# Block loop ahead of the weight products, and the last batch's routing from centred rows

### What does this kernel compute?

```python
x = x + _L2_xattn_ref(...)
x = x + _L2_ffn_ref(layernorm(x), ...)     # top 2 of 8 experts per row (silu), one shared expert
x = x + _L3_xattn_ref(ctx, layernorm(x), ...)   # 8 heads of 128
x = x + _L3_ffn_ref(layernorm(x), gate_w, w1, w3, w2)

def _layernorm(x, eps=1e-05):
    m = jnp.mean(x, axis=-1, keepdims=True)
    v = jnp.var(x, axis=-1, keepdims=True)
    return (x - m) / jnp.sqrt(v + eps)

def _L3_ffn_ref(x, gate_w, w1, w3, w2):
    logits = jnp.einsum('btd,de->bte', x, gate_w)
    probs = softmax(logits)
    expert_weights, expert_indices = jax.lax.top_k(probs, 2)
    expert_weights = expert_weights / expert_weights.sum(-1, keepdims=True)
    ...                                    # silu(x w1_e) * (x w3_e) w2_e for the two experts of a row
```

### Which lines change?

Three things are edited. The weight products of all three engines stand behind `blocks(F2)`, in the banks 4 to 6 and 0 of PSUM in place of 4 to 7; the read-back of the third stage's last batch, which lay where the products put their transposed weights, goes to `act_out`. On VectorE the products' low parts are interleaved with the first two `add_results`. For the last batch of the fourth stage, VectorE takes the mean off the rows (`centre`), TensorE transposes these rows, and the logits are multiplied by the inverse deviation in `take_logits`; `normalise` follows `x_high` on ScalarE.

```diff
--- before.py
+++ after.py
@@ -234,7 +234,7 @@
         ys_dram = [nc.dram_tensor(f"ys_dram{r}", [2 * B * S, D], f32, kind="Internal").ap() for r in range(2)]
-        ys_back = [[hhl[:, 0:1024].bitcast(f32), hhl[:, 1024:2048].bitcast(f32), aw[:, 384:1408], vrows[:, 0:1024]],
+        ys_back = [[hhl[:, 0:1024].bitcast(f32), hhl[:, 1024:2048].bitcast(f32), aw[:, 384:1408], None],
                    [shared[:, b * 2 * S:(b + 1) * 2 * S] for b in range(NB)]]
         xb = [shared[:, j * 2 * XR:(j + 1) * 2 * XR].rearrange("p (h c) -> p h c", h=2) for j in range(3)]
@@ -306,7 +306,7 @@
         b_hi, b_lo, b_down, b_yT = sem("b_hi"), sem("b_lo"), sem("b_down"), sem("b_yT")
         yr_ps, yr_done = sem("yr_ps"), sem("yr_done")
-        xw_in = sems("xw_in", 2)
+        xw_in, xc_ready = sem("xw_in"), sem("xc_ready")
         xwT_ps, xwT_done, ab_ps, ab_hi, ab_lo, cols_ps, cols_done = (
             sem("xwT_ps"), sem("xwT_done"), sem("ab_ps"), sem("ab_hi"), sem("ab_lo"), sem("cols_ps"),
@@ -512,6 +512,7 @@
             f.g_banks, f.h_banks, f.y_banks = banks_of(f)
+        AB_BANKS = ((4, 5), (6, 0))
         BLOCK_BANKS, SUM_BANK, BACK_BANK = (2, 3, 5), 6, 4
@@ -773,6 +774,13 @@
                     sp.wait_ge(results_out[j], 16 * 2 * (r + 1) * len(range(j, NBLK, 3)))
                 for b in range(NB):
+                    if ys_back[r][b] is None:
+                        for h in range(2):
+                            t0 = b * TB + 2 * h
+                            sp.dma_start(act_out[h][:].rearrange("p (t n) -> p t n", t=2),
+                                         ys_dram[r].rearrange("(p t k) d -> p t (k d)", p=P, k=2)[:, t0:t0 + 2, :]
+                                         ).then_inc(batch_in[b], 16)
+                        continue
                     sp.dma_start(ys_back[r][b].rearrange("p (t n) -> p t n", t=TB),
                                  ys_dram[r].rearrange("(p t k) d -> p t (k d)", p=P, k=2)[:, tiles(b), :]
@@ -782,7 +790,7 @@
             for r in range(2):
                 sp.dma_start(xwraw[r].rearrange("p (e n) -> p e n", e=4),
-                             xw[r * 4:(r + 1) * 4, :, :].rearrange("e p n -> p e n")).then_inc(xw_in[r], 16)
+                             xw[r * 4:(r + 1) * 4, :, :].rearrange("e p n -> p e n")).then_inc(xw_in, 16)
             sp.wait_ge(parts_out, 16 * len(SPLITS))
             blocks(F2)
@@ -1129,7 +1137,7 @@
                 for j, w in enumerate((ah, bh)):
                     act.wait_ge(ab_ps, 2 * r + j + 1)
-                    a.activation(w[:, r * 512:(r + 1) * 512], bank(4 + 2 * r + j), ACT.Copy,
+                    a.activation(w[:, r * 512:(r + 1) * 512], bank(AB_BANKS[r][j]), ACT.Copy,
                                  scale=1.0 if j else LD ** -0.5).then_inc(ab_hi, 1)
@@ -1374,20 +1382,20 @@
             def ready_for(func):
-                a.activation(act_out[0][:, 0:1], ident[:, 0:1], func)
+                a.activation(xsum[:, 0:1], ident[:, 0:1], func)
             for l in range(3):
                 feed(FFNS[l], attention(l))
             route_exp(F2, 2)
             route_exp(F2, 3)
+            ready_for(ACT.Silu)
+            blocks(F2)
             setup_round(0)
             setup_round(1)
             act.wait_ge(cols_ps, 1)
             a.activation(qcol[:], bank(3)[:, 0:LH], ACT.Copy, scale=LD ** -0.5)
             a.activation(ycol[:], bank(3)[:, LH:LH + 1], ACT.Identity, bias=xc[:, 3 * LH:3 * LH + 1]
                          ).then_inc(cols_done, 1)
-            ready_for(ACT.Silu)
-            blocks(F2)
             ready_for(ACT.Exp)
             normalise(6, 0)
@@ -1396,8 +1404,8 @@
             wide()
             wide_result(3)
+            x_high(7, 3, bank(7))
             normalise(7, 3)
-            x_high(7, 3, bank(7))
             route_exp(F3, 3)
             ready_for(ACT.Silu)
@@ -1449,7 +1457,14 @@
                 ins.then_inc(q_ready, 1)
-            def take_logits(f, b, src):
+            def centre(b):
+
+                dve.wait_ge(mv_ready, NB * 7 + b + 1)
+                for t in range(b * TB, (b + 1) * TB):
+                    ins = v.tensor_scalar(xn[:, t, :], x[:, t, :], mv[:, t, 0:1], None, ALU.subtract)
+                ins.then_inc(xc_ready, 1)
+
+            def take_logits(f, b, src, centred=False):
                 r, c = f.route, tiles(b)
                 dve.wait_ge(lg_ps, NB * r + b + 1)
@@ -1463,7 +1478,12 @@
                     st.link(v.tensor_tensor(lg, lg, bcast(gbias[:], TB, 1), ALU.add))
                 st.link(v.tensor_reduce(lmax[:, c], lg, AX.X, ALU.max))
-                v.tensor_tensor(lsub[:, c, :], lg, bcast(lmax[:, c], NE, 2), ALU.subtract).then_inc(lsub_ready, 1)
+                ins = v.tensor_tensor(lsub[:, c, :], lg, bcast(lmax[:, c], NE, 2), ALU.subtract)
+                if centred:
+                    st.link(ins)
+                    dve.wait_ge(rs_ready, NB * f.index + b + 1)
+                    ins = v.tensor_tensor(lsub[:, c, :], lsub[:, c, :], bcast(rstd[:, c], NE, 2), ALU.mult)
+                ins.then_inc(lsub_ready, 1)
             def last_ranks(b):
@@ -1581,7 +1601,7 @@
                     dve.wait_ge(ab_hi, 2 * r + j + 1)
                     c = slice(r * 512, (r + 1) * 512)
-                    v.scalar_tensor_tensor(lw[:, c], bank(4 + 2 * r + j), 1.0 if j else LD ** -0.5,
+                    v.scalar_tensor_tensor(lw[:, c], bank(AB_BANKS[r][j]), 1.0 if j else LD ** -0.5,
                                            hi[:, c].bitcast(f32), ALU.mult, ALU.subtract).then_inc(ab_lo, 1)
@@ -1937,11 +1957,14 @@
             def add_results(f, b):
-                dve.wait_ge(batch_in[b], 16 * (F0.U + f.sparse + 1))
+                dve.wait_ge(batch_in[b], 16 * (F0.U + f.sparse + 1 + (b == NB - 1)))
                 for k in range(2):
                     for t in range(b * TB, (b + 1) * TB):
                         o = t % TB * 2 * D + k * D
-                        ins = v.scalar_tensor_tensor(x[:, t, :], ys_back[f.sparse][b][:, o:o + D], share[k][:, t:t + 1],
+                        y = ys_back[f.sparse][b]
+                        if y is None:
+                            y, o = act_out[t % TB // 2], o % 512
+                        ins = v.scalar_tensor_tensor(x[:, t, :], y[:, o:o + D], share[k][:, t:t + 1],
                                                      x[:, t, :], ALU.mult, ALU.add)
                     if k == 0:
@@ -1955,12 +1978,13 @@
             for l in range(3):
                 feed(FFNS[l], attention(l))
+            blocks(F2)
             products_low(0)
+            st.link(add_results(F2, 0))
+            x_stats(0)
             products_low(1)
-            blocks(F2)
-            for b in range(2):
-                st.link(add_results(F2, b))
-                x_stats(b)
+            st.link(add_results(F2, 1))
+            x_stats(1)
             x_scale(0)
             x_low(6, 0, xg[0])
@@ -1968,8 +1992,9 @@
             wide()
             add_back(WIDE_NTH, 3, bank(7))
+            centre(3)
             x_low(7, 3, bank(7))
-            take_logits(F3, 3, bank(7))
+            take_logits(F3, 3, bank(7), centred=True)
             last_ranks(3)
             choose(F3, 3)
@@ -2044,25 +2069,26 @@
             def products(r):
-                pe.wait_ge(xw_in[r], 16)
+                pe.wait_ge(xw_in, 16 * 2)
                 for j in range(3):
                     for e in range(4):
                         ins = nc.tensor.transpose(bank(j)[:, e * P:(e + 1) * P],
                                                   xwraw[r][:, e * 512 + j * P:e * 512 + (j + 1) * P], ident[:])
                     ins.then_inc(xwT_ps, 1)
                 pe.wait_ge(xwT_done, 3 * r + 3)
+                if r == 0:
+                    pe.wait_ge(yr_done, NBLK)
                 for e in range(4):
                     c = slice(e * P, (e + 1) * P)
-                    ins = mm(bank(4 + 2 * r)[:, c], xwT[:, c], xwT[:, 512 + e * P:512 + (e + 1) * P],
+                    ins = mm(bank(AB_BANKS[r][0])[:, c], xwT[:, c], xwT[:, 512 + e * P:512 + (e + 1) * P],
                              start=True, stop=True)
                 ins.then_inc(ab_ps, 1)
                 for e in range(4):
                     mm(bank(3)[:, 4 * r + e:4 * r + e + 1], xwT[:, 512 + e * P:512 + (e + 1) * P],
                        xc[:, 4 * r + e:4 * r + e + 1], start=True, stop=True)
-                second = use7(ab_lo, 4) if r else bank(5)
                 for e in range(4):
                     c = slice(e * P, (e + 1) * P)
-                    ins = mm(second[:, c], xwT[:, 1024 + e * P:1024 + (e + 1) * P],
+                    ins = mm(bank(AB_BANKS[r][1])[:, c], xwT[:, 1024 + e * P:1024 + (e + 1) * P],
                              xwraw[r][:, e * 512 + 3 * P:e * 512 + 4 * P], start=True, stop=True)
                 ins.then_inc(ab_ps, 1)
@@ -2490,7 +2516,7 @@
                 feed(FFNS[l], attention(l))
             pe.wait_ge(med_lo, 1)
```

(14 more changed lines are left out.)

### What does the profiler show before the change?

The page is one execution under the profiler, slowest core; times in us unless marked ns, Lnnn a source line. Parts: engine busy times, 40 slices in busy tenths (PEclk is TensorE's granted clock), DMA queues, the critical chain, the costliest instruction groups (busy, mean ns, idle before and its releaser), DMA issues. The chain is left out here.

```text
span 1481.1 us, 24418 instructions
## 1 busy us (share of the span) xinstructions
PE 1274.2 (86%) x7846; PEld 1102.0 (74%) x7846; DVE 1030.5 (70%) x2300; ACT 832.8 (56%) x1716; POOL 579.4 (39%) x946
## 2 busy tenths in 40 slices
PE   4899898899999999989858993789999999936993
PEld 3788676787888888778747892678888788826993
DVE  4776689797766666867754664777777777744775
ACT  3456776666555555555535772566666666623562
POOL 7333622313075565112550453322544344431443
PEclk7899999999999999989978996999999999967997
DMA  4221141149455554011033997900000000017994
GB/s 114 69 58 45 41 161 63 33 106 184 71 194 196 195 200 167 23 50 44 21 94 126 322 342 153 167 1 1 1 12 5 1 15 1 12 39 265 382 390 150
DMA packets 97582, 167.18 MB, mean 113 GB/s; under 512 B 12849, under 2 KB 65003, under 8 KB 91695
## 3 DMA queue, kind: packets, MB, share of 16 engines
q1 hardware_dynamic: 92463, 157.13, 36.1%
q0 software_dynamic: 4992, 8.48, 1.6%
HBM read 104.21 MB, written 52.33 MB: 106 GB/s over the span
## 5 line engine op out<-in xcount | busy, mean ns | idle before, releaser
L1064 POOL TENSOR_SCALAR shared<-shared,xrd 128x589 f32<-128x589 f32 x128 | 98.2, 767 | 216.6 <-DVE xrd L1851 216.1
L1989 PE MATMUL psum<-xh,wl 128*128 128x512 f32 (+1 forms) x424 | 163.4, 385 | 5.7 <-ACT act_out L1221 2.4
L1747 DVE TENSOR_TENSOR hhl<-psum,hhl 128x512 fp32r<-128x512 f32 x208 | 141.9, 684 | 32.9 <-ACT hhl L1233 29.7
L1990 PE MATMUL psum<-xl,wh 128*128 128x512 f32 (+1 forms) x432 | 161.6, 374 | 0.3 <-issue 0.3
L1991 PE MATMUL psum<-xh,wh 128*128 128x512 f32 (+1 forms) x432 | 161.8, 375 | 0.0
L1743 DVE TENSOR_TENSOR psum<-act_out,psum 128x512 f32<-128x512 f32 x128 | 88.9, 696 | 84.2 <-PE psum L1991 75.0
L1297 ACT ACTIVATE hhl<-psum 128x512 fp32r<-128x512 f32 (+1 forms) x160 | 95.3, 595 | 91.2 <-PE psum L2379 88.8
L1221 ACT ACTIVATE act_out<-psum 128x512 f32<-128x512 f32 x128 | 76.5, 598 | 117.9 <-PE psum L1991 117.5
L1856 DVE TENSOR_TENSOR hhl<-psum,hhl 128x512 fp32r<-128x512 f32 (+1 forms) x160 | 109.8, 687 | 28.4 <-ACT hhl L1297 26.1
L1233 ACT ACTIVATE hhl<-psum 128x512 fp32r<-128x512 f32 x208 | 123.2, 593 | 2.2 <-DVE psum L1743 2.1
L1289 ACT ACTIVATE shared<-psum,xnm 128x589 f32<-128x589 f32 x128 | 96.2, 751 | 32.8 <-DVE xnm L1845 31.3
(11 more groups left out here) (381 smaller groups left out, 3967.6 us busy)
## 6 DMA issues: line engine op xcount, KB each, us to landing
xs_dram<-aw SPq DMA_DIRECT2D x4, 4615.0 KB
parts_dram<-shared SPq DMA_DIRECT2D x8, 1536.0 KB, 6.5
wh<-parts_dram SPq DMA_DIRECT2D x24, 512.0 KB
wl<-parts_dram SPq DMA_DIRECT2D x23, 512.0 KB
parts_dram<-shared SPq DMA_DIRECT2D x9, 1024.0 KB, 5.2
ab<-parts_dram SPq DMA_DIRECT2D x8, 1024.0 KB
wh<-parts_dram SPq DMA_DIRECT2D x8, 1024.0 KB
kb<-parts_dram SPq DMA_DIRECT2D x14, 512.0 KB
```

The lines of the kernel that those rows point to most:

```text
L1064: g.tensor_scalar(xprob[m % XS], xprob[m % XS], xrd[:, z], 1.0, ALU.mult, ALU.mult).then_inc(x_norm, 1)
L1747: v.tensor_tensor(hl[k % 4], h_bank(f, k), hh[k % 4].bitcast(f32), ALU.subtract).then_inc(f.h_ready, 1)
L1989: mm(dst, ll, rh, start=start, stop=False)
L1990: mm(dst, lh, rl, start=False, stop=False)
```

### How fast was the old version?

| what | value |
|---|---|
| timed runs | median 1469.68 us, 1468.7 to 1470.14 |
| profiled execution, its own time | 1482.8 us |
| its span in the profile | 1481.1 us |
| TensorE (PE) busy | 1274.2 us, 86% |
| VectorE (DVE) busy | 1030.5 us, 70% |
| ScalarE (ACT) busy | 832.8 us, 56% |
| GpSimd (POOL) busy | 579.4 us, 39% |
| mean granted TensorE clock | 0.946 of full speed |
| granted clock, 791 to 803 us | 0.98 |
| granted clock, 803 to 811 us | 0.60 |
| granted clock, 896 to 914 us | 0.56, with TensorE idle |
| granted clock, 1305 to 1320 us | 0.59 |

### Faster or slower?

Faster: a run takes 1.0% less time than it did.

The changed kernel takes 1454.43 us, the median of four timed runs (1452.74 to 1455.7), against 1469.19 us before. The ratio is 0.9898, with a 95% interval of 0.9881 to 0.9915: 14.8 us or 1.0% faster. Timed again later, beside nine more runs of the kernel before (1467.62 us), it took 1454.39 us, which is 13.2 us less; the ratio, with its interval, is 0.9900 (0.9882 to 0.9918), or 12.0 to 17.3 us.

What follows compares the result with a forecast made beforehand. It took both changed stretches as bound by what stands in order before TensorE's work, not by that work. Gains of 9.6 and 3.4 us, 13.0 off 1469.7, gave 1456.7; it predicted 1456.5 us, range 1452.5 to 1462.

Steps and rivals of the forecast that it cites:

- The wait ahead of the first block: Third stage's first block: about 12.4 us of weight products leave the path, VectorE's shares limit the gain to about 9.6 us.
- The products are free in the gap: Behind the third stage's blocks: the products fit into TensorE's 19.03 us idle time, even at some 15 us partly lower-clocked.
- Nothing lost: Gap behind the third stage's blocks: the moved products cost nothing there and win nothing.
- VectorE's four low parts: Gap behind the third stage's blocks: these lie in VectorE's waits for the read-back and for the transposes.
- The last batch: Fourth stage's last routing: centred rows' transposes start 3.85 us earlier, the extra multiplication costs about 0.4, net 3.4 us.
- The sum: Whole kernel: 9.6 + 3.4 = 13.0 us off 1469.7, which gives 1456.7 us.
- The way to a slower kernel: Gap: lower-clock products overrun by 13 us or more, delaying attention entry, some 1474 us; slower by over 0.2% had 0.03.

### Why was the prediction right?

It gave 1456.7 us by its sum and 1456.5 as its forecast, with a range of 1452.5 to 1462; 1454.4 us were measured, twice, 14.8 and 13.2 us under the kernel before as timed beside it. The main cause of the measured gain is the order: with the blocks put ahead of the weight products, and nothing else, the kernel took 1457.8 us against 1467.7 before, 9.9 of some 13 us.

- **The wait ahead of the first block.** It was said that the products hold the first block back, that 12.4 us of them leave the front, and that only 9.6 come back, since VectorE still computes the routes' shares (the weights with which the experts' results are later added) ahead of the block's low part. In the traces the first low part came 14.64 us after the last transposes of the third stage's dense part before the change and 4.85 us after it, 9.79 us less. With the shares moved behind the blocks as well it came after 2.31 us, and that kernel took 1451.2 us against 1454.4 beside it. So the step was right in its size and in its reason. What it left out is a part of the 12.4 us: the block's own transposes moved by 11.43 us (from 12.88 to 1.45 us after the dense part's last), and 0.90 us more could come back between them and the low part. In the old order the transposes took 0.69 us in place of 0.41, and ScalarE loaded a function table (1.28 us from 802.98) before it could make the high part at 804.39; in the new order that load runs at 774.76, ahead of the dense part's last transposes.
- **The products are free in the gap.** It was said that behind the blocks they fit into TensorE's 19.03 us of idle time, even if part of them ran at the lower clock and took 15 us. They ran from 871.41 to 883.40, 12.0 us, all at the granted clock of 1.00, and left 7.11 us of idle time. With the products left out altogether the kernel took 1454.7 us, no less than with them. "Nothing lost" was 0.21 us short: from VectorE's first addition of read-back rows to TensorE's first transposes of the fourth stage it takes 9.08 us with products and 8.87 without. It was also said that VectorE's four low parts lie in its waits. Two do; the other two, 1.26 us from 885.00, run between the first batch's statistics and the second batch's additions, which start 4.73 us after the first batch's in place of 3.55. So these additions lie beside later steps of GpSimd's deviation for the first batch, for which TensorE's entry waits. Five of these small steps, in order, took 0.37, 0.30, 0.31, 0.20 and 0.28 us with the products and 0.25, 0.30, 0.20, 0.20 and 0.20 without. The Trainium skill, "GPSIMD Engine Reference", section 1 "Specifications", says that GpSimd shares its SBUF interfaces with VectorE and contends with VectorE instructions that have two inputs from SBUF; these additions are of that kind and the longer steps agree, but no run here took the additions away, so the cause of the 0.21 us is argued and not shown.
- **The last batch.** For the routing of the fourth stage's last batch, 3.85 us were predicted from transposing rows that are centred but not yet normalised, less 0.4 for multiplying the logits by the inverse deviation afterwards. Measured were 3.94 and 0.23, so 3.71 net; with this part alone in the kernel before, the stretch from the last statistics to the first step of the ranks fell from 10.72 to the same 7.01 us, and the kernel took 1464.4 us against 1467.7. That timing scatters by 8.6 us and holds anything from 0.7 to 6.9 us; the size rests on the trace.
- **The sum.** The measured terms are 9.79 + 3.71 - 0.21 = 13.3 us, beside 13.0 predicted. The first timing gave 14.8 us and a second one 13.2, with intervals that hold both. That the second meets the terms within 0.1 us is luck, since the stretch ahead of all that was changed took from 774 to 790 us in eight profiled runs. From the dense part's last transposes to the end the changed kernel took 675.94 and 675.76 us in two traces, against 690.93 in the one trace before: 15.0 and 15.2 us less, 1.7 to 1.9 more than the terms. The block loop from its first low part to the read-back took 99.6 to 100.3 us in the six runs with the new order and 100.2 and 101.2 in the two with the old one, which leaves room for a few tenths there and proves none. The kernel with the centred routing alone runs the block loop of the kernel before and the same code behind the ranks, and took 1.0 and 0.7 us less in these two stretches than the one trace before. So most of the excess is scatter between traces and not a gain of the change.
- **The way to a slower kernel.** It was said that products at the lower clock could overrun the gap by 13 us or more and give some 1474 us. The sum doesn't give that: 1456.7 and 13 make 1469.7 us, as before, and 1474 would take an overrun of 17. The case was far off in any event, since TensorE still had 7.11 us of idle time left behind the products.

### What carries over to other kernels?

When work stands ahead of a stage that doesn't need it, look for the next long idle stretch of all the engines that it uses, and check there which chain ends last; here the same 12 us of work held the next stage back by 9.8 us at one place (12.3 with the shares out of the way) and by 0.2 at the other. What comes back is set by the next thing in order on any engine, so read the other engines' queues at that point: VectorE's 3.6 us of small share computations kept 2.5 us of the gain, and moving them brought it in (4.85 us became 2.31). A scale factor per row can be applied behind a product instead of ahead of it, which takes a slow chain (here 3.1 us of small GpSimd steps, then 1.65 us on ScalarE) off the path to a decision. The price here was 0.87 us of centring on VectorE and 0.23 us for one small multiplication.

### What did the runs show of the hardware?

The common front of the kernel, the same instructions in the same order, took 774 to 781 us in seven profiled runs and 790 in one. Compared instruction by instruction, the kernel with the order alone was 2.6 us behind the one without products at a matmul near 60 us (61.22 against 58.60), long ahead of any difference in code, 3.6 us at the next group of the same matmuls (66.34 against 62.76), 5.2 us at the projection behind it (70.33 against 65.11), and 6.4 us at the dense part's last transposes. Of these steps the second came with a longer wait for a DMA, 2.42 us in place of 1.45. The third, 1.6 us, came with the clock: from 66 to 70 us the first kernel had a granted clock of 0.59 and 17 matmuls, the second 1.00 and 29, and the same ten matmuls took 2.03 us in the first and 1.28 in the second. The mean granted clock of the runs was 0.946 to 0.957. A difference of 1 to 2 us between two kernels of this length is better read from the stretch that was changed than from the whole time.

After the read-back, and in spite of 12 us of products, the entry into the fourth stage ran its first matmuls at half clock as before; its first four transposes took 1.09 us in both kernels. The granted clock was 1.00 from 871 to 883 us, 0.67 from 883 to 891, with TensorE idle for 7.11 us between the products' last matmuls and these transposes, and 0.50 from 891 to 899:

```profile
871.00:883.00 12.00, 10.22 (x88) 9.75 (x88) 3.33 (x9) 5.52 (x11) 4.43 (x5) 1.00 0.36 112
883.00:891.00 8.00, 0.89 (x7) 0.83 (x7) 6.62 (x29) 3.46 (x8) 4.15 (x13) 0.67 1.12 250
891.00:899.00 8.00, 5.62 (x15) 4.18 (x14) 3.11 (x5) 2.51 (x4) 1.58 (x8) 0.50 1.24 182
```

These lines are stretches of the kernel after: bounds, length, busy time of TensorE, its weight loads, VectorE, ScalarE and GpSimd, then the granted clock, the DMA share and GB/s. The level of 0.50 is 1.2 of 2.4 GHz. Filling the gap's beginning therefore won nothing at its end.

GpSimd's small steps are also longer beside the centring of the last batch, VectorE instructions with one tensor input. The first two took 0.28 and 0.31 us in both traces of the whole change and in the one of the centred routing alone, and 0.19 to 0.20 us in the two kernels without it, and the deviation's whole chain took 3.30 us in the kernel after against 3.07 before. It cost nothing there, since the chain isn't last.
